# A sparse top-2 mixture in layer 3, and layer 0's collecting joined to its tiles

### What is the reference?

```python
def _L0_ffn_ref(x, W1, b1, W2, b2, Wr, br):      # E, D, H = 8, 128, 512
    routing_probs = jax.nn.softmax(x @ Wr + br, axis=-1)
    indices = jnp.argmax(routing_probs, axis=-1)
    out = jnp.zeros_like(x)
    for i in range(num_experts):
        mask = (indices == i).astype(x.dtype)[..., None]
        xi = x * mask
        h = jax.nn.relu(xi @ W1[i] + b1[i])
        out = out + (h @ W2[i] + b2[i])
    return out

def _L3_ffn_ref(x, Wr1, br1, Wr2, br2, Ws1, bs1, Ws2, bs2, We1, be1, We2, be2):   # E, K, C, I = 8, 2, 128, 512
    xf = x.reshape(-1, Cc)
    logits = jax.nn.relu(xf @ Wr1 + br1) @ Wr2 + br2
    gates = jax.nn.softmax(logits, axis=-1)
    tg, ti = jax.lax.top_k(gates, K)
    tg = jax.nn.softmax(tg / K, axis=-1)
    out = jax.nn.silu(xf @ Ws1 + bs1) @ Ws2 + bs2
    for e in range(E):
        h = jax.nn.silu(xf @ We1[e] + be1[e]) @ We2[e] + be2[e]
        w = jnp.sum(tg * (ti == e), axis=-1)
        out = out + w[:, None] * h
    return out.reshape(Bb, Tt, Cc)

x = x + jnp.tanh(g_ffn[0]) * _L0_ffn_ref(_layernorm(x), ...)
...
x = x + jnp.tanh(g_ffn[3]) * _L3_ffn_ref(_layernorm(x), ...)
```

### What was edited?

Layer 3's mixture becomes sparse as well. A new block `sparse_top2` computes the router, both picks of each token and their weights; it gives each of the 8192 picks a place in 39 tiles of 256 rows and scatters the rows (128 values, the row of the result, the weight times the gate) with 64 indirect transfers. While they go out it computes the shared expert and the weighted second biases of the picked experts for all tokens, each product a single fp32 one, adds them to `x_t`, and transposes `x_t` into `xn_t`. The tile loop is layer 0's, with Silu on ScalarE, and with VectorE copying the tokens' transposes and scaling the outputs. The results are scattered to two rows per token; 16 loads bring them back, VectorE adds both to the transposed `x`, and the sums go straight to the output, so that `store` falls away. The weight rows of layer 3 are laid out in DRAM during the attention `a4`, the token tiles are zeroed at the start of the program, and the row numbers of unused places are written in layer 0's plan by one transfer of 9984 single values. In layer 0, `collect_sparse` moves into the block of `experts_sparse`, and 32 small copies of row numbers become 8.

```diff
+            sp.wait_ge(k.sp3_zero_in, 16 * nt3)
+            sp.wait_ge(spare_ready, 2)
+            sp.dma_start(k.sp3_x_d[:, P:P + 1].rearrange("(n p) o -> p (n o)", n=nt3 * SH), spare3,
+                         allow_slow_non_contiguous=True).then_inc(k.sp3_spare_in, 16)
...
-            for b in range(B):
-                dve.tensor_copy(stage[b // TPG][:, b % TPG * R + P:(b % TPG + 1) * R], ids[:, b:b + 1]).then_inc(ids_ready, 1)
+            step(dve.tensor_scalar(spare3, iota[:, 0:nt3 * SH], float(P), None, ALU.mult))
+            dve.tensor_scalar(spare3, spare3, part, float(2 * T), ALU.add, ALU.add).then_inc(spare_ready, 1)
+            for g in range(G):
+                dve.tensor_copy(stage[g].rearrange("p (i c) -> p i c", i=TPG)[:, :, P],
+                                ids[:, TPG * g:TPG * (g + 1)]).then_inc(ids_ready, 1)
...
+            for i in range(NY):
+                sp.wait_ge(y_out[i], 16 * SH * len(range(i, nt, NY)))
+            for g in range(G):
+                sp.dma_start(rows[g].rearrange("p (i d) -> p i d", i=TPG),
+                             k.sp_y_d[g * GT:(g + 1) * GT, :].rearrange("(i p) d -> p i d", i=TPG)).then_inc(rows_in[g], 16)
...
+            for g in range(G):
+                pe.wait_ge(rows_in[g], 16)
+                wait_past(pe, scaled, g - 3)
+                for i in range(TPG):
+                    ins = pe.transpose(k.bank[1 + g % 4][:, i * P:(i + 1) * P], rows[g][:, i * P:(i + 1) * P], k.ident[:, :])
+                ins.then_inc(turned, 1)
...
+def sparse_top2(nc, k, name, nt, d, out):
...
+    NW, NX, NY, NM = 5, 5, 4, 8
...
+    SHB, SYB = [k.bank[i] for i in (1, 2, 5, 6)], [k.bank[i] for i in (7, 3)]
+    X, Y = k.bank[0], SYB
...
+        @block.gpsimd
+        def _(pool):
+            def fetch(t):
+                if t >= NW:
+                    pool.wait_ge(y_done, t - NW + 1)
+                pool.indirect_dma_start(wt[t % NW], None, k.sp3_w_d[:, :],
+                                        bass.IndirectOffsetOnAxis(expert_i[:, t:t + 1], 0)).then_inc(w_in[t % NW], 16)
+
+            def send(t):
+                pool.wait_ge(y_ready, t + 1)
+                for s in range(SH):
+                    pool.indirect_dma_start(k.sp3_y_d[:, :], bass.IndirectOffsetOnAxis(home[t % NM][:, s:s + 1], 0),
+                                            ys[t % NY][:, s * P:(s + 1) * P], None).then_inc(y_out[t % NY], 16)
...
+            pool.wait_ge(k.sp3_w_in, k.sp3_w_n)
+            pool.wait_ge(k.sp3_spare_in, 16)
+            pool.wait_ge(marks_ready, 4 * G)
+            pool.wait_ge(places_ready, 1)
+            for b in range(B):
+                g, i = b // TPG, b % TPG
+                if i == 0:
+                    pool.wait_ge(staged, 2 * (g + 1))
+                for m in range(2):
+                    pool.indirect_dma_start(k.sp3_x_d[:, :], bass.IndirectOffsetOnAxis(slot_i[m][:, b:b + 1], 0),
+                                            stage[m][g][:, i * R:(i + 1) * R], None).then_inc(scattered, 16)
+            for t in range(nt + 3):
+                if t < nt:
+                    fetch(t)
+                if t >= 3:
+                    send(t - 3)
...
+            sp.wait_ge(scattered, 16 * 2 * B)
+            for t in range(nt):
+                if t >= NX:
+                    sp.wait_ge(y_ready, t - NX + 1)
+                sp.dma_start(xs[t % NX].rearrange("p (s r) -> p s r", s=SH),
+                             k.sp3_x_d[t * TS:(t + 1) * TS, :].rearrange("(s p) d -> p s d", s=SH)).then_inc(x_in[t % NX], 16)
+            for i in range(NY):
+                sp.wait_ge(y_out[i], 16 * SH * len(range(i, nt, NY)))
+            for g in range(G):
+                for m in range(2):
+                    at = m * T + g * GT
+                    sp.dma_start(sums[m][g].rearrange("p (i d) -> p i d", i=TPG),
+                                 k.sp3_y_d[at:at + GT, :].rearrange("(i p) d -> p i d", i=TPG)).then_inc(rows_in[g], 16)
...
+            def shared_first(g):
+                for j in range(J):
+                    if g >= 1:
+                        pe.wait_ge(sh_ready, J * (g - 1) + j + 1)
+                    pe.matmul(SHB[j], ws1[:, j * P:(j + 1) * P], tokens(k.xn_t, g * GT, GT),
+                              start=True, stop=True).then_inc(sh_done, 1)
...
+                if g == 1:
+                    pe.wait_ge(hot_ready, 1)
+                    pe.matmul(k.bank[0][:, 0:B * E], upper, flat(hot), start=True, stop=True)
+                    pe.matmul(k.bank[7][:, 0:B * E], k.mean[:, :], flat(hot), start=True, stop=True).then_inc(counted, 1)
+            pe.wait_ge(staged, 2 * G)
+            pe.wait_ge(tot_read, 1)
+            shared_first(0)
+            for g in range(G):
+                if g + 1 < G:
+                    shared_first(g + 1)
...
+                ins.then_inc(gates_turned, 1)
+            pe.wait_ge(be2_in, 16)
+            pe.wait_ge(sh_ready, J * G)
+            for g in range(G):
+                pe.wait_ge(gates_copied, g + 1)
+                if g >= 2:
+                    pe.wait_ge(be2_added, g - 1)
+                pe.matmul(k.bank[1 + g % 2], be2, tokens(gates_t, g * GT, GT), start=True, stop=True).then_inc(be2_done, 1)
...
+                for i in range(TPG):
+                    at = g * GT + i * P
+                    ins = pe.transpose(k.bank[(0, 4)[g % 2]][:, i * P:(i + 1) * P], k.x_t[:, at:at + P], k.ident[:, :])
+                ins.then_inc(out_turned, 1)
+            pe.wait_ge(out_copied, G)
+            turn(0)
+            for t in range(nt):
+                first(t)
+                if t + 1 < nt:
+                    turn(t + 1)
+                if t >= 1:
+                    second(t - 1)
+            second(nt - 1)
...
+            for g in range(G + 1):
+                for j in range(J):
+                    if g < G:
+                        act.wait_ge(sh_done, J * g + j + 1)
+                        if g >= 2:
+                            act.wait_ge(sy_done, g - 1)
+                        act.activation(sh[g % 2][:, j, :], SHB[j], ACT.Silu, bias=k.b1_3[:, j:j + 1]).then_inc(sh_ready, 1)
+                if g >= 1:
+                    act.wait_ge(sy_done, g)
+                    if g >= 3:
+                        act.wait_ge(added, g - 2)
+                    act.activation(res[(g - 1) % 2], SYB[(g - 1) % 2], ACT.Identity, bias=gbs2, scale=gate).then_inc(res_ready, 1)
+            for g in range(G):
+                act.wait_ge(out_turned, g + 1)
+                act.activation(tokens(k.xn_t, g * GT, GT), k.bank[(0, 4)[g % 2]], ACT.Copy).then_inc(out_copied, 1)
+            for t in range(nt):
+                if t >= 2:
+                    act.wait_ge(y_done, t - 1)
+                for j in range(J):
+                    act.wait_ge(h_done, J * t + j + 1)
+                    act.activation(ht[t % 2][:, j, :], SHB[j][:, 0:TS], ACT.Silu,
+                                   bias=wt[t % NW][:, 2 * J * P + j:2 * J * P + j + 1]).then_inc(h_ready, 1)
+            o_h = out.rearrange("b s d -> s b d")
+            for g in range(G):
+                act.wait_ge(summed, 2 * (g + 1))
+                act.dma_start(o_h[:, TPG * g:TPG * (g + 1), :], sums[0][g].rearrange("p (b d) -> p b d", b=TPG)).then_inc(stored, 16)
+            act.wait_ge(stored, 16 * G)
...
+                cols = slice(TPG * g, TPG * (g + 1))
+                dve.tensor_copy(mark(0, g, 0), ids[:, cols]).then_inc(marks_ready, 1)
+                dve.tensor_scalar(mark(1, g, 0), ids[:, cols], float(T), None, ALU.add).then_inc(marks_ready, 1)
+                dve.tensor_copy(mark(0, g, 1), slot1[:, cols]).then_inc(marks_ready, 1)
+                dve.tensor_copy(mark(1, g, 1), slot2[:, cols]).then_inc(marks_ready, 1)
+            dve.wait_ge(marks_ready, 4 * G)
+            dve.wait_ge(counted, 1)
...
+            step(dve.tensor_tensor(ca, pos, hot1, ALU.mult))
+            step(dve.tensor_tensor(cb, pos, hot2, ALU.mult))
+            step(dve.tensor_reduce(slot1, ca, AX.X, ALU.add))
+            step(dve.tensor_reduce(slot2, cb, AX.X, ALU.add))
+            step(dve.tensor_copy(slot_i[0], slot1))
+            step(dve.tensor_copy(slot_i[1], slot2))
+            dve.sem_inc(places_ready, 1)
+            dve.sem_inc(read_done, 1)
...
+            def take_x(t):
+                dve.wait_ge(x_in[t % NX], 16 * (t // NX + 1))
+                dve.tensor_copy(home[t % NM], xs[t % NX].rearrange("p (s r) -> p s r", s=SH)[:, :, P])
+                dve.wait_ge(tr_done, t + 1)
+                if t >= 2:
+                    dve.wait_ge(h_done, J * (t - 1))
+                dve.tensor_copy(xt[t % 2], X[:, 0:TS]).then_inc(x_ready, 1)
+
+            def give_y(t):
+                dve.wait_ge(y_done, t + 1)
+                if t >= NY:
+                    dve.wait_ge(y_out[t % NY], 16 * SH * (t // NY))
+                for s in range(SH):
+                    at = s * R + P + 1
```

(153 more changed lines are left out.)

167 lines of the change are left out of this document (162 added, 5 removed).

### Where does the old version spend its time?

How to read it: one execution, slowest core, us unless ns; L and a number is a source line. 1 busy time by engine, 2 the same in 40 slices (tenths; PEclk the granted TensorE clock), 3 DMA queues, 4 the chain that set the end, 5 groups by cost and what they waited for, 6 DMA issues and landing times. The chain is left out here.

```text
span 3550.0 us, 74091 instructions
## 1 busy us (share of the span) xinstructions
PE 3141.1 (88%) x25690; PEld 2483.1 (70%) x25690; DVE 2262.7 (64%) x4255; ACT 2179.9 (61%) x5916; POOL 580.1 (16%) x842
## 2 busy tenths in 40 slices
PE   7999985768857995999999899998899998799998
PEld 5888874746634563888888688886788886377776
DVE  5777772436653553877777577776566665377776
ACT  4777762134633443655555577776676777489997
POOL 2222213630110110100100122221222220011110
PEclk9999996888968996999999899999999999799999
DMA  8000002523204220000000000000000000000000
GB/s 154 15 0 0 0 0 45 175 87 100 72 6 117 60 59 22 18 9 9 18 1 0 7 0 0 0 0 0 1 0 0 0 0 1 0 18 12 12 6 24
DMA packets 125962, 93.39 MB, mean 26 GB/s; under 512 B 49336, under 2 KB 106880, under 8 KB 125792
## 3 DMA queue, kind: packets, MB, share of 16 engines
q1 hardware_dynamic: 119984, 73.88, 8.5%
q0 software_dynamic: 5808, 17.24, 1.5%
HBM read 64.02 MB, written 31.27 MB: 27 GB/s over the span
## 5 line engine op out<-in xcount | busy, mean ns | idle before, releaser
L1653 DVE TENSOR_TENSOR f_h_lo<-f_h,f_h_hi 128x512 fp32r<-128x512 f32 x576 | 409.2, 713 | 112.9 <-ACT f_h_hi L1608 110.9
L1507 PE MATMUL score<-f_x_hi,f_w_hi 128*128 (+1 forms) x832 | 351.4, 422 | 13.9 <-DVE f_x_lo L1626 13.9
L1509 PE MATMUL score<-f_x_lo,f_w_hi 128*128 (+1 forms) x832 | 326.8, 393 | 0.0
L1508 PE MATMUL score<-f_x_hi,f_w_lo 128*128 (+1 forms) x832 | 325.3, 391 | 0.0
L1598 ACT ACTIVATE f_silu<-score 128x512 f32<-128x512 f32 x256 | 153.3, 599 | 220.5 <-PE score L1509 220.4
L748 ACT ACTIVATE work_layer<-work_layer 128x128 f32<-128x128 f32 x512 | 199.1, 397 | 123.0 <-DVE work_layer L694 123.0
L748 ACT ACTIVATE work_attention<-work_attention 128x128 f32<-128x128 f32 x512 | 199.0, 396 | 123.2 <-DVE work_attention L694 123.2
L1075 DVE TENSOR_REDUCE work_layers<-score 128x4 f32<-128x512 f32 x256 | 165.0, 687 | 137.3 <-PE score L989 137.0
L1647 DVE TENSOR_TENSOR f_h<-score,f_silu 128x512 f32<-128x512 f32 x256 | 176.4, 689 | 112.5 <-PE score L1509 110.5
L748 ACT ACTIVATE work_attention<-score,work_attention 128x128 f32<-128x128 f32 x512 | 183.3, 387 | 98.3 <-DVE work_attention L694 98.3
L675 DVE COPY work_attention<-bank 128x512 f32<-128x512 f32 x128 | 88.5, 691 | 233.7 <-PE bank L597 233.7
(11 more groups left out here) (389 smaller groups left out, 7978.6 us busy)
## 6 DMA issues: line engine op xcount, KB each, us to landing
qk_rows<-work_layers SPq DMA_DIRECT2D x16, 512.0 KB, 4.6
work_layers<-qk_rows SPq DMA_DIRECT2D x128, 64.0 KB
o_rows<-work_layers SPq DMA_DIRECT2D x128, 64.0 KB
work_layers<-o_rows SPq DMA_DIRECT2D x32, 256.0 KB, 3.4
raw_experts<-in_L_ffn_We SPq DMA_DIRECT2D x16, 256.0 KB, 2.9
work_layers<-token_rows SPq DMA_DIRECT2D x23, 129.0 KB, 2.5
token_rows<-expert_rows SPq DMA_DIRECT2D x23, 128.0 KB, 5.4
work_layer<-in_x SPq DMA_DIRECT2D x8, 256.0 KB, 3.3
```

Of the source, the lines that this page charges most:

```text
L1507: pe.matmul(bank, wh[:, at:at + P], hi, start=first, stop=False)
L1508: pe.matmul(bank, wl[:, at:at + P], hi, start=False, stop=False)
L1509: return pe.matmul(bank, wh[:, at:at + P], lo, start=False, stop=last)
L1653: dve.tensor_tensor(slot(hl, j), slot(h, j % NH), slot(hh, j).bitcast(F32), ALU.subtract).then_inc(lo_ready, 1)
```

### What were the times without the change?

| | us |
|---|---|
| time, median of 3 runs | 3554.29 (3549.61 to 3556.1) |
| the profiled execution, its own time | 3552.01 |
| its span in the trace | 3550.0 |
| mean granted TensorE clock | 0.941 |

### What happened to the run time?

Faster: a run takes 4.4% less time than it did.

The changed kernel takes 3398.83 us (median of 4, 3393.61 to 3404.07) against 3555.13 us before on the same chip: ratio 0.9563, 95% interval [0.9546, 0.9581], by the ratio 155 us less. The profiled execution is the fastest of the four, with a span of 3391.9 us.

A forecast was written before the change was run, and what follows sets the result against it. ScalarE was taken to pace the old loop; its replacement, a chain from 3066.5 through 3092, 3120, 3201, 3212 and 3372 to 3400 us, is 150 less than 3550, with layer 0 about 5 less. Predicted 3399 us, between 3375 and 3424.

The forecast's parts named there:

- router, from the last layer norm's end: Layer 3's router products after 3066.5 us: old groups took about 3.6 us each; overlapped better, they should end near 3092.
- picks, weights, counts, places: After layer 3's router: softmax and picks about 8.5 us, weights and marks 9, counting and places 10.5; places at 3120.
- 64 scatters: Layer 3, GpSimd: one scatter every 1.264 us as in layer 0, 81 us, to 3201.
- last scatter's end to the first hidden product: Layer 3, before the tiles: 10.6 us as layer 0 needed from its last scatter, so 3212.
- 39 tiles: Layer 3's tile loop: 4.0 us each in steady state as in layer 0, slow first one, 160 us, to 3372.
- tail: After the last product: 3.7 us to last descriptor, 3 landing, 12 for 16 loads, 8 for landing, adds, store; 3400.
- layer 0: Layer 0 gains about 5 us: no block boundary in the 11.1 us before the first load, 8 mark copies for 32.
- What set the old loop's pace: Layer 3's old dense mixture: ScalarE sets its pace, with two passes over each hidden block, 201.1 + 201.0 us.
- The scatters set the start of the tiles, and the shared expert hides behind them: Layer 3: shared expert, bias product and transposes, about 80 us of TensorE begun some 10 us earlier, mostly hide behind scatters.
- The second transfer of row numbers: Spare-row transfer writes 9984 four-byte cells where 5888 landed in 9.8 us; overlaps a few scatters, costs little.

### Why the prediction held

The change cut 155 us because layer 3's experts are computed on 39 tiles of 256 rows, 9984 rows, instead of all 4096 tokens for each of eight experts, 32768 rows. In the profiled executions layer 3's part went from 483.5 to 328.2 us. Computing every tile twice added 159.5 us to the loop, little over 4 us a tile, and brought the kernel to 3567.8 us, beside 3558.6 for the kernel before. The other form of the work was not the cause. With one of the three products left out of the dense loop the kernel was 25 us faster, not 155. And the plain fp32 product that the new block uses is the dearer form: the shared expert, which the changed kernel still computes for all tokens, took TensorE 55.2 us in it, where the dense loop took 46.5 us an expert (418.2 for nine). Taken over the whole loop, 256 rows cost 2.9 us before and 4.3 us in the tile loop; there are only 30% as many of them.

The forecast, 3399 us with a range of 3375 to 3424, met the measured 3398.8. Its steps, priced from layer 0's sparse block and the old router, came out as follows in the profiled execution.

| step | forecast, us | measured, us |
|---|---|---|
| router, from the last layer norm's end | 25.5 | 18.8 |
| picks, weights, counts, places | 28 | 25.4 |
| 64 scatters | 81 | 81.7 |
| last scatter's end to the first hidden product | 10.6 | 6.3 |
| 39 tiles | 160 | 166.1 |
| tail | 28 | 30.0 |
| layer 0 | 5 less | 6.9 less (4.1 to 6.3 less in four other kernels with the same layer 0) |

**What set the old loop's pace: wrong.** The forecast said that ScalarE's two passes set it. TensorE did. It was busy 416.6 of 424 us, and ScalarE, busy 385.8, waited 18.2 us for it. With one of TensorE's three products left out the dense loop went from 418.2 to 395.3 us, which it could not have done at ScalarE's pace. The sum did not use this step, since it took the whole stage away. It would have misled whoever tried to tune the dense loop: ScalarE's two passes are the next limit, 23 us further down.

**The router: the size was off in the profiled execution, by its clock.** The last layer norm's end to the first scatter was put at 53.5 us and took 44.2. In the profiled executions of five kernels that leave this stretch as it is (tiles one gather ahead, one pick scattered, no shared expert, every tile twice, layer 0's collecting apart) it took 53.1 each time. The stretch of the router in the changed kernel, then in the one with the earlier gather:

```profile
3063.70:3082.50 18.80, 17.33 (x81) 9.56 (x82) 0.20 (x2) 5.42 (x8) 0.50 (x2) 0.88 0.01 2
```

```profile
3068.30:3096.00 27.70, 26.20 (x81) 14.21 (x81) 0.19 (x2) 5.42 (x8) 0.50 (x2) 0.58 0.00 1
```

The same 81 products ran at a mean granted clock of 0.88 in one and 0.58 in the other. The forecast had taken its price from a router at 0.51, so it fits the executions at the lower clock, with 27.7 us for the router and 25.4 for picks and places where 25.5 and 28 had been forecast.

**The scatters set the start of the tiles, and the shared expert hides behind them: right.** GpSimd issued one every 1.264 us, a few of them later, 81.7 us in all, and TensorE then waited 13.1 us for rows. Without the shared expert's 55 us on TensorE the kernel took the same time (ratio to before 0.9560 against 0.9563), and with 32 scatters instead of 64 the tiles started 13.4 us earlier, not 41, as TensorE's other work then came last.

**39 tiles at 4.0 us: the size was off by 6 us.** From the third tile on a tile took 4.17 us, where layer 0's had taken 4.06; that makes 4 us. The first two tiles took 10.4 us, where layer 0's had taken 8.5; that makes 2, and it is the clock: the second tile's first products took 2.04 us here and 1.10 in the kernel with the earlier gather. The forecast also had wrong what sets a tile's time. It named TensorE's 3.8 us of weight loads beside GpSimd's three descriptors. What it left out is the loop between them, which layer 0's price already held (there TensorE waited for gathered weights in 4 tiles of 22, 3.6 us in all). The gather for tile t is issued only after the results of tile t-4 have been sent, and those wait for VectorE; then it takes 4.6 us to land in the median, and 4.3 to 6.4 us where the chain of work passes through it. TensorE waited 10.4 us for gathered weights. Asking one tile earlier removed these waits: the loop fell from 166.1 to 148.5 us, 15 us of that clear of the clock, and the kernel to 3387.8 us. The Trainium skill, "Perfetto Trace Analysis", DMA Instruction — SWDGE (GPSIMD), says that such an instruction's bar ends with the making of the descriptors and not with the data. The trace agrees: the bars last 0.98 us, and the product that needs the weights starts over 4 us later. Adding up bars can't show such a loop.

**The tail: right within 2 us.** Sixteen loads took 13.1 us to issue where 12 had been forecast.

**Layer 0: right in kind.** The forecast put 5 us down to the missing block boundary and the fewer copies. The layer's part took 6.9 us less. With only the collecting put back into its own block that part took 8.5 us longer, 6.1 of them between the last product and the first load. Four other kernels with the joined block took 4.1 to 6.3 us less than the kernel before, so the boundary's 6.1 us are all of the gain that shows. The second transfer of row numbers landed in 22.4 us, where layer 0's own had taken 9.8, and cost nothing that shows, as forecast: the 32 scatters, whose first few ran beside it, took 40.3 us against 40.4.

**The sum.** The forecast stood for a span near 3395 us; the profiled one is 3391.9 us, of an execution that took 3393.6 us, 5 under the median, at the highest mean clock of the four (0.935 against 0.931 to 0.933). Layer 3 began 2.2 us later than the forecast implied (3063.7 us, against 3066.5 less 5), mostly because layer 0 had begun 3.6 us later and gave 1.9 more than forecast. From there on the terms forecast come to 333.1 us and 328.2 were measured: 9.3 less for router, picks and places, 4.3 less from the last scatter to the first tile, against 6.1 more for the tiles, 2 for the tail and 0.7 for the scatters. The 9 us of the router are the clock of that one execution. The others are errors that cancel in part, and the closeness of the total, better than that of its terms, is luck.

### What carries over to other kernels?

Where a stage is replaced by one that the same kernel already runs at another size, price it from that one's rows, part by part: scatter, start, tiles and tail here came out within 7 us each, the router by its clock. A part that repeats needs one more look, for the loop that closes through a queue that serves two purposes: a gather that stands behind a store in issue order waits for the store's producer, and one more tile of lead cost nothing and gave 17 us, some 15 of them clear of the clock. When two chains run side by side, take from the longer, and only as much as the gap to the other (13 us here).

### What did the runs show of the hardware?

GpSimd's indirect transfers of 128 rows cost it 1.264 us each, back to back, whether the rows hold 516 or 520 bytes. From the first of 64 to the last it took 79.65 us without the shared expert beside them and 80.7 with it, where four of them were up to 0.4 us longer. They are a serial cost that grows with the number of transfers, 82 of the stage's 328 us.

TensorE's clock can fall while its instructions follow each other without a gap. In the kernel with the earlier gather a group of router products (8 of 32x8) went from 1.05 to 1.87 us between 3075 and 3078 us, in the middle of an unbroken row of products. In the changed kernel's profiled execution it fell only with the router's last products, at about 3082 us, which is worth 9 us. The Trainium skill, "TensorE: Matmul & The Clock Gate", Part 1: The HAM clock gate, names two rates for the array, 1.2 and 2.4 GHz. The trace agrees: the same group stands at 1.05 us and then at 1.87, and other stretches of TensorE's work stand at a granted clock of 1.00 and of 0.50. The timeline of TensorE in the kernel with the earlier gather:

```profile
3075.07 1.05 PE L2199 MATMUL score<-wr3b,work_layer 32*128 32x8 f32 x8
3076.05 1.76 PE L2192 MATMUL score<-xn_t,wr3a 128*32 128x512 f32 x2
3077.74 1.87 PE L2199 MATMUL score<-wr3b,work_layer 32*128 32x8 f32 x8
```

What makes it fall in some executions and not in others stays open.

Behind a wait TensorE began at the lower clock. In the changed kernel TensorE stood 13.1 us before the tiles, and the first two tiles took 10.4 us, their first groups of hidden products 2.04 us each. With 32 scatters in place of 64 TensorE worked until just before the tiles, these groups took 1.10 us and the two tiles 6.6 us. After waits of 14.1 us (earlier gather) and 59.7 us (no shared expert) the two tiles took 8.2 and 8.5 us, so a longer wait did not cost more.

A plain fp32 product of 128x128 weights with 512 columns took TensorE 0.86 us at full clock (64 of them in 55 us), while the dense loop took 0.73 us for the three rounded products that stand in for one (576 such threes in 418.2 us).
